# Handing on the local attention by half of the heads, one PSUM bank each

**Profiler page.** The page is one execution under the profiler, slowest core; times in us unless marked ns, Lnnn a source line. Parts: engine busy times, 40 slices in busy tenths (PEclk is TensorE's granted clock), DMA queues, the critical chain, the costliest instruction groups (busy, mean ns, idle before and its releaser), DMA issues.

```text
span 207.8 us, 4183 instructions; the slowest of 8 cores (203.1 to 207.8 us)
## 1 busy us (share of the span) xinstructions
PE 180.2 (87%) x1544; PEld 148.8 (72%) x1544; DVE 142.3 (68%) x439; ACT 121.0 (58%) x277; POOL 64.6 (31%) x74
## 2 busy tenths in 40 slices
PE   0397679997799998799998878898999999999994
PEld 0133456594587767678776666777999999999994
DVE  2278983776657885667885475669589999937522
ACT  2235754654667864677853795448654573586840
POOL 0275534260190324100518395101021007650000
PEclk9999996799999999999999999999999999999999
DMA  6999980020007302000020002800000000000001
GB/s 93 279 314 323 355 285 25 0 54 0 0 0 271 136 3 51 0 3 0 2 54 0 5 0 50 353 3 2 0 5 0 0 3 2 3 0 0 3 0 50
DMA packets 5394, 14.19 MB, mean 68 GB/s; under 512 B 461, under 2 KB 3327, under 8 KB 4991
## 3 DMA queue, kind: packets, MB, share of 16 engines
q1 hardware_dynamic: 4511, 7.66, 12.6%
q0 software_dynamic: 576, 5.68, 7.7%
q10 hardware_dynamic: 288, 0.59, 1.0%
HBM read 12.60 MB, written 0.26 MB: 62 GB/s over the span
## 4 chain that ended last, share of the span: by engine, by line
PE 71%; ACT 12%; DVE 10%; issue 3%; DMA 2%; POOL 0%; DVEq 0%; ACTq 0%
PE ps L909 59%; PE ps L916 6%; PE ps L912 5%; DVE ge L796 2%; DMA x<-x 2%; ACT qkT L507 2%; ACT bufB L516 1%; ACT ge L553 1%; DVE bufB L627 1%; ACT bufA L494 1%; DVE stats L654 1%; ACT bufB L512 1%; ACT bufC L524 1%; DVE xn L668 1%; DVE hT L784 1%
## 5 line engine op out<-in xcount | busy, mean ns | idle before, releaser
L380 POOL TENSOR_TENSOR bufA<-bufB,tab_sin 128x512 f32<-128x512 f32 x16 | 24.7, 1552 | 48.5 <-DVE bufB L627 24.7
L587 ACT ACTIVATE qkT<-ps,small 128x256 f32<-128x256 f32 x64 | 25.7, 473 | 9.4 <-PE ps L909 9.3
L909 PE MATMUL ps<-m_w,qkT 128*128 128x128 f32 x256 | 30.9, 276 | 0.0
L909 PEld LDWEIGHTS ps<-m_w,qkT 128*128 128x128 f32 x256 | 29.7, 192 | 0.2
L909 PE MATMUL ps<-x_hi,m_w_hi 128*128 128x256 f32 x64 | 20.2, 316 | 0.0
L909 PE MATMUL ps<-wqkv,hT 128*128 128x512 f32 x24 | 16.2, 824 | 2.6 <-ACT xT L477 2.6
L909 PE MATMUL ps<-x_hi,m_w_lo 128*128 128x256 f32 x64 | 17.9, 280 | 0.0
L909 PE MATMUL ps<-x_lo,m_w_hi 128*128 128x256 f32 x64 | 17.9, 280 | 0.0
L858 DVE SCALAR_TENSOR_TENSOR fast<-ps,comb,fast 128x128 f32<-128x128 f32 x32 | 9.6, 344 | 10.7 <-PE ps L909 10.5
L912 PE MATMUL ps<-ident,bufB 128*128 128x128 f32 x104 | 15.8, 287 | 1.3 <-DVE bufB L627 1.3
L909 PEld LDWEIGHTS ps<-qkT 64*128 64x128 f32 (+1 forms) x256 | 12.5, 166 | 5.4 <-issue 3.4
(11 more groups left out here) (201 smaller groups left out, 422.8 us busy)
## 6 DMA issues: line engine op xcount, KB each, us to landing
m_w_hi<-in_m_w POOLq DMA_DIRECT2D x1, 2048.0 KB, 17.9
m_w<-in_m_w SPq DMA_DIRECT2D x1, 2048.0 KB, 8.2
m_w<-in_m_w POOLq DMA_DIRECT2D x1, 2048.0 KB, 9.6
vmix<-v SPq DMA_DIRECT2D x8, 130.0 KB, 2.3
m_w<-in_wqkv SPq DMA_DIRECT2D x1, 768.0 KB, 14.7
wqkv_hi<-in_wqkv POOLq DMA_DIRECT2D x1, 768.0 KB, 12.0
m_w<-in_w SPq DMA_DIRECT2D x1, 684.0 KB, 13.1
w_hi<-in_w POOLq DMA_DIRECT2D x1, 684.0 KB, 10.7
```

Source lines behind the costliest of these rows:

```text
L380: return nc.gpsimd.tensor_tensor(bufA[:, j, hs].rearrange("p h (a n) -> p h a n", a=2), halves[:, :, ::-1], tab, ALU.mult)
L587: last = nc.scalar.activation(hbuf[:, s, a % 2, 2 * t + i, :], bank[:, 1 - t, S * i:S * (i + 1)], ACT.Relu, bias=m_b1[:, a, 2 * t + i:2 * ...
L909: return nc.tensor.matmul(out, a, b, start=start, stop=stop, skip_group_check=shared)
```

**Old kernel.**

| | before |
|---|---|
| time, median of 3 runs | 208.84 us (207.97 to 209.22) |
| profiled execution, its own time | 209.91 us |
| its span, slowest core (core 2) | 207.8 us (cores: 203.1 to 207.8) |
| PE busy | 180.2 us, 87% |
| PEld (weight loads, beside PE) | 148.8 us, 72% |
| DVE (VectorE) busy | 142.3 us, 68% |
| ACT (ScalarE) busy | 121.0 us, 58% |
| POOL (GpSimd) busy | 64.6 us, 31% |
| chain that ended last | PE 71%, ACT 12%, DVE 10%, issue 3%, DMA 2% |

**Computes.**

```python
h = shift_token(x)                       # second half of the channels from the token before
q, k, v = split(h @ wqkv)                # 8 heads of 64
q = l2norm(q) * qs;  k = l2norm(k) * ksc
q = q * cos * scale + rotate_half(q) * sin * scale
k = k * cos / scale + rotate_half(k) * sin / scale
# windows of 64 tokens; each looks at itself and at the window before it
sim = einsum('bhwid,bhwjd->bhwij', 8 * q, look_around(k))
sim = where((i < j) | (i > j + 64) | (j == -1), -max, sim)
o = softmax(sim) @ look_around(v)
x = x + o @ wo
h = layernorm(shift_token(x));  a, g = split(h @ w1 + b1)
x = x + (a * gelu(g)) @ w2 + b2
```

**Modification.** From the squares of the projections to the division, a beat now handles one half of the heads, which is one PSUM bank, and its semaphore counts halves. The beats turn (the transposes of the rotated queries and keys), max (formerly part of sim), exp, turn_p, pv and mean become four for each layer and sequence instead of two. The squares, the sums, the scaling and the rotation stay in one beat for a tile but run as two instructions with a signal after each. Half 0 of the first two is the queries, half 1 the keys; after the transposes, half h holds the heads 2i + h. The scores still wait for both halves, and so does the transposition of the output. The lists of turns of all four engines are new; that of TensorE is shown, the others are left out.

```diff
@@ -49,8 +49,10 @@
 
     return [(name, l, t) for name, t in (
         ("qk", 0), ("norm", 0), ("qk", 1), ("unit", 0), ("norm", 1), ("rot", 0), ("v", 0), ("unit", 1),
-        ("v", 1), ("rot", 1), ("turn", 0), ("sim", 0), ("turn", 1), ("exp", 0),  ("sim", 1),
-        ("exp", 1), ("turn_p", 0), ("pv", 0), ("turn_p", 1), ("mean", 0), ("pv", 1), ("turn_o", 0), ("mean", 1), ("turn_o", 1),
+        ("v", 1), ("rot", 1), ("turn", 0), ("turn", 1), ("sim", 0), ("max", 0), ("max", 1), ("turn", 2), ("turn", 3),
+        ("exp", 0), ("exp", 1), ("sim", 1), ("max", 2), ("max", 3), ("turn_p", 0), ("turn_p", 1), ("exp", 2), ("exp", 3),
+        ("pv", 0), ("pv", 1), ("mean", 0), ("mean", 1), ("turn_p", 2), ("turn_p", 3), ("turn_o", 0),
+        ("pv", 2), ("pv", 3), ("mean", 2), ("mean", 3), ("turn_o", 1),
         ("wo", 0), ("ln", 0),
         ("ln_out", 0), ("gate", 0), ("product", 0), ("down", 0))]
...
@@ -83,10 +85,10 @@
 TURNS = {
-    "PE": "aaaaaaaaabbbeaaaaaaaabbaabbbbbbaabbaaaaaaaffababaabbaffbbaabbaaaaaabbbbbgbbaagbababbaabggaabbaabbbbbbaaaaabbaabbabbabbaaabbabbabbbbpbpmmmmmbmmbmmmbbbmmmmbmbmmmqmmqnnnnmmmnnnnnnnmnnnnmmmnmmmnnnmnnnnmppppppppppppnnnnqqqqqqqqqqqqmmnnnppppnqqqqpqnnnpqmnabeemnwwwwwwwwwwwwwwww",
+    "PE": "aaaaabbaaaabaaeaaaaaaaaaaaaaaabbaaaaaaaaaaabbbbaaaafabbbbbfababbbbaabbbffbbbbabbbbbbbbbbbaabbbgbaaaabaaaaagbabaaaabbaaaaaaabaaaaaaaggaaaabbaaabbbbbbabbabbbbbababbbaabbbabbbbbbbbbbbbabbbabbppmmmmmbmmbmmmbbbmmmmbmbmmmqqmnnnnmnnnnnnnmmnnnmmmmmnnppppppppppppnnmmmnnnnmnnnnmqqqqqqqqqqqqnnnnnmmqqqqppppnpnnpqmqnabeemnwwwwwwwwwwwwwwww",
...
...
@@ -283,6 +285,14 @@
 
             return TILES * l + t + 1
 
+        def half(l, t, h):
+
+            return 2 * (TILES * l + t) + h + 1
+
+        def scaled(l, t, h):
+
+            return 3 * l + (2 + h if t else 1)
+
         def product(l, what):
             return len(MLP_PRODUCTS) * l + MLP_PRODUCTS.index(what) + 1
...
@@ -421,11 +431,12 @@
                     pool.wait_ge(gs["qc_ready"][s], a + 1)
 
                     pool.wait_ge(gs["qkn_ready"][s], unit(a, t))
-                    sin_part(a, s, t, 0)
+                    sin_part(a, s, t, 0).then_inc(gs["r_ready"][s], 1)
                 if name == "rot":
-                    pool.wait_ge(gs["qn_ready"][s], unit(a, t))
                     if t == 1:
-                        sin_part(a, s, t, 0)
+                        pool.wait_ge(gs["qn_ready"][s], scaled(a, t, 0))
+                        sin_part(a, s, t, 0).then_inc(gs["r_ready"][s], 1)
+                    pool.wait_ge(gs["qn_ready"][s], scaled(a, t, 1 if t else 0))
                     sin_part(a, s, t, 1).then_inc(gs["r_ready"][s], 1)
                 if name == "scores":
                     pool.wait_ge(gs["raw_ready"][s], t + 1)
...
@@ -490,9 +501,10 @@
-                    act.wait_ge(gs["qk_done"][s], unit(a, t))
-                    nc.scalar.activation(bufA[:, j].rearrange("p (a h) n -> p a (h n)", a=2),
-                                         bank[:, 2 * t:2 * t + 2, :], ACT.Square).then_inc(gs["qk_sq"][s], 1)
+                    for h in range(2):
+                        act.wait_ge(gs["qk_done"][s], half(a, t, h))
+                        nc.scalar.activation(bufA[:, j, HEADS * h:HEADS * (h + 1)].rearrange("p h n -> p (h n)"),
+                                             bank[:, 2 * t + h, :], ACT.Square).then_inc(gs["qk_sq"][s], 1)
                     if t == 0:
                         nc.scalar.copy(bufB[:, j, 0:HEADS].rearrange("p h n -> p (h n)"), bank[:, 2 * t, :]).then_inc(gs["qc_ready"][s], 1)
                 if name == "norm":
...
@@ -503,25 +515,28 @@
                     by_heads = bank[:, t, :].rearrange("p (h n) -> p h n", n=DIM_HEAD)
                     nc.scalar.copy(v[:, s, t, :, 0:DIM_HEAD], by_heads).then_inc(gs["v_ready"][s], 1)
                 if name == "turn":
-                    act.wait_ge(gs["qkT_done"][s], unit(a, t))
-                    nc.scalar.copy(qkT[:, s, :, tok(t)], bank[:, 2 * t:2 * t + 2, :].rearrange("p a (b n) -> p (a b) n", n=P)
+                    i, h = divmod(t, 2)
+                    act.wait_ge(gs["qkT_done"][s], half(a, i, h))
+                    nc.scalar.copy(qkT[:, s, 4 * h:4 * h + 4, tok(i)], bank[:, 2 * i + h, :].rearrange("p (b n) -> p b n", n=P)
                                    ).then_inc(gs["qkT_ready"][s], 1)
                 if name == "exp":
-                    act.wait_ge(gs["max_ready"][s], unit(a, t))
-                    if t == 1:
-                        last = nc.scalar.activation(bufB[:, j], bufA[:, j], ACT.Exp, scale=8.0)
+                    i, h = divmod(t, 2)
+                    j, rows = TILES * s + i, slice(HEADS * h, HEADS * (h + 1))
+                    act.wait_ge(gs["max_ready"][s], half(a, i, h))
+                    if i == 1:
+                        last = nc.scalar.activation(bufB[:, j, rows], bufA[:, j, rows], ACT.Exp, scale=8.0)
                     else:
-                        for h in range(HEADS):
-                            head = h // 4 + 2 * (h % 4)
+                        for k in range(4):
                             last = nc.scalar.activation(
-                                bufB[:, j].rearrange("p a b -> p (a b)")[:, h * P:(h + 1) * P],
-                                bank[:, 2 * t + h // 4, P * (h % 4):P * (h % 4) + P], ACT.Exp,
-                                scale=q_factor[:, j, head:head + 1],
-                                bias=ssq[:, j, 8 + h:9 + h])
+                                bufB[:, j, rows].rearrange("p a b -> p (a b)")[:, k * P:(k + 1) * P],
+                                bank[:, 2 * i + h, P * k:P * k + P], ACT.Exp,
+                                scale=q_factor[:, j, 2 * k + h:2 * k + h + 1],
+                                bias=ssq[:, j, 8 + 4 * h + k:9 + 4 * h + k])
                     last.then_inc(gs["p_ready"][s], 1)
                 if name == "turn_p":
-                    act.wait_ge(gs["pT_done"][s], unit(a, t))
-                    nc.scalar.copy(bufC[:, j].rearrange("p (a h) n -> p a (h n)", a=2), bank[:, 2 * t:2 * t + 2, :]
+                    i, h = divmod(t, 2)
+                    act.wait_ge(gs["pT_done"][s], half(a, i, h))
+                    nc.scalar.copy(bufC[:, TILES * s + i, HEADS * h:HEADS * (h + 1)].rearrange("p h n -> p (h n)"), bank[:, 2 * i + h, :]
                                    ).then_inc(gs["pT_ready"][s], 1)
                 if name == "turn_o":
                     act.wait_ge(gs["oT_done"][s], unit(a, t))
...
@@ -678,15 +693,9 @@
             def cos_part(l, s, t, part):
 
                 j = TILES * s + t
-                if t == 1:
-                    return vt(bufC[:, j].rearrange("p (a h) n -> p a h n", a=2), bufB[:, j].rearrange("p (a h) n -> p a h n", a=2),
-                              tab_cos[:, l, t].unsqueeze(2).to_broadcast([P, 2, HEADS, DIM_HEAD]), ALU.mult)
                 hs = slice(HEADS * part, HEADS * (part + 1))
                 return vt(bufC[:, j, hs], bufB[:, j, hs],
                           tab_cos[:, l, t, part].unsqueeze(1).to_broadcast([P, HEADS, DIM_HEAD]), ALU.mult)
-
-            def by_head(ap):
-                return ap.rearrange("p a b -> p (a b)").rearrange("p (h n) -> p h n", h=HEADS)
 
             def beat(s, name, a, t):
                 j, bank = TILES * s + t, ps[s]
...
@@ -738,47 +747,58 @@
                     dve.wait_ge(g["o0_done"], s + 1)
                     vt(res[:, js], bank[:, 3, 0:S].rearrange("p (t n) -> p t n", t=TILES), x0[:, js], ALU.add).then_inc(g["res_ready"], 1)
                 if name == "norm":
-                    dve.wait_ge(gs["qk_sq"][s], unit(a, t))
-                    link(nc.vector.tensor_reduce(qk_n[:, j], bufA[:, j], AX_X, ALU.add))
+                    for h in range(2):
+                        dve.wait_ge(gs["qk_sq"][s], half(a, t, h))
+                        hs = slice(HEADS * h, HEADS * (h + 1))
+                        last = nc.vector.tensor_reduce(qk_n[:, j, hs], bufA[:, j, hs], AX_X, ALU.add)
+                    link(last)
                     nc.vector.tensor_scalar(qk_n[:, j], qk_n[:, j], 1e-24, None, ALU.max).then_inc(gs["qkn_ready"][s], 1)
                     if t == 0:
                         dve.wait_ge(tab_ready, a + 1)
                         dve.wait_ge(gs["qc_ready"][s], a + 1)
-                        cos_part(a, s, t, 0)
+                        cos_part(a, s, t, 0).then_inc(gs["u_ready"][s], 1)
                 if name == "unit":
                     dve.wait_ge(gs["qkr_ready"][s], unit(a, t))
                     dve.wait_ge(gs["qkn_ready"][s], unit(a, t))
                     link(newton(ssq[:, j], qk_n[:, j], newt[:, j]))
                     if t == 1:
-                        vt(bufB[:, j], bank[:, 2:4, :].rearrange("p a (h n) -> p (a h) n", n=DIM_HEAD),
-                           ssq[:, j].unsqueeze(2).to_broadcast([P, 16, DIM_HEAD]), ALU.mult).then_inc(gs["qn_ready"][s], 1)
+                        for h in range(2):
```

(129 more changed lines are left out.)

**Effect.** Run time went down by 4.0%.

The changed kernel takes 200.48 us (median of 4 runs, 200.28 to 200.83), against 209.03 us before (4 runs, 207.97 to 209.22): ratio 0.9603, 95% interval 0.9566 to 0.9640. It is faster by 8.5 us. In some executions of any of these kernels one die runs at a lower clock throughout; the comparisons here leave those out.

The account below looks back on a forecast made before the run. The prediction took TensorE to bound the kernel: 208.8 us, less 2.5 for hand-overs and 1 for the maximum and exponential chain, plus 1.5 of added cost, gives 206.8 us, range 203.0 to 211.0 us.

Parts of the forecast that it names:

- TensorE bounds the kernel: In the two-layer attention TensorE is busy 7.6 to 9.7 of every 10 us, lacking only 0.3 us from 90 to 100 us.
- an early hand-over only helps where it stands still: TensorE's waits in the parts now halved: 3.0 us copied queries and keys, 1.3 divided output, 0.7 copied probabilities.
- what the halved hand-overs themselves save: Each exposed hand-over of a copy should lose 0.4 to 0.5 us; about 2.5 of 5.0 us of TensorE waits go.
- The shorter chain through maximum and exponential: Halves shorten the path through maximum and exponential by perhaps 0.5 us in each layer, 1 us more saved.
- the 5.0 us as the limit of the gain: TensorE's waits for copied queries and keys, divided output and copied probabilities, 5.0 us in all, of which about 2.5 go.
- 1 to 1.5 us of fixed cost on the path: Split instructions add some 5 us each on ScalarE and VectorE, mostly beside TensorE's work; 1 to 1.5 us on the path.
- The way to the other side: At a layer's start in-order TensorE waits out max and exp, 1 to 2 us lost twice; with fixed costs, 211.5 us.

**Why the prediction was wrong, and where it was right.**

**The main cause.** The kernel became faster by 8.5 us because the halves and the new order of turns came together. Neither gives anything by itself: the halves under the old turns took 210.1 us, whole tiles under the new turns 214.7 us, the kernel before 209.0 us and both together 200.5 us. The new turns put the other sequence's projections and transposes where TensorE waited for the MLP and the layer norm, and pull each attention together more tightly. With whole tiles that tight order waits on itself; with halves the next engine starts a half earlier, and the order works. Taking the early starts away under the new turns, with instructions and turns kept, cost 20.3 us, some 12 us of it at full clock (an estimate, spans times granted clock).

How TensorE's idle time is filled shows best behind the first output projection. TensorE before the change, core 6 (start, us, operation; idle time before it and its releaser in brackets):

```profile
46.72 0.42 PE L912 MATMUL ps<-ident,hT 128*128 128x128 f32 x2 [0.55 <-DVE hT L784]
...
47.82 1.14 PE L909 MATMUL ps<-yT,fast 64*128 64x256 f32 x8 [0.46 <-ACT yT L491]
50.11 0.44 PE L916 MATMUL ps<-ident,xn 128*128 128x128 f32 x2 [1.15 <-DVE xn L668]
```

and after:

```profile
44.01 0.42 PE L932 MATMUL ps<-ident,hT 128*128 128x128 f32 x2 [0.33 <-DVE hT L804]
44.29 1.10 PE L929 MATMUL ps<-wqkv,hT 128*128 128x512 f32 x2
45.22 0.60 PE L936 MATMUL ps<-ident,bufC 128*128 128x128 f32 x4
...
48.62 0.44 PE L936 MATMUL ps<-ident,xn 128*128 128x128 f32 x2 [0.41 <-DVE xn L683]
```

Before, TensorE waited 0.55 us for the stream, 0.46 us for the fast-weight queries and 1.15 us for the normalised rows of sequence 0. After, a value projection (wqkv, hT) and the transposes (bufC) of sequence 1 lie between, and 0.33 and 0.41 us are left.

**Right: TensorE bounds the kernel, and an early hand-over only helps where it stands still.** On core 7, at full clock in both kernels, the two attention blocks went from 117.4 to 110.7 us. TensorE was busy for 102.1 and 101.9 us of that, and its idle time fell from 15.4 to 8.8 us: the gain of 6.8 us there is all idle time but 0.2 us.

**Too high: what the halved hand-overs themselves save.** The prediction counted 5.0 us of waits at them and expected 2.5 us to go. On core 7 these waits were 3.0 us for the queries and keys, 1.4 for the divided output and 0.7 for the probabilities; after it they were 2.4, 0.5 and nothing, 2.2 us less. But the rotated queries and keys, handed on by halves too, now cost a wait of 1.1 us that was not there, so 1.1 us net is what the halved stages gave. And the halves without the new turns gave nothing: 210.1 us. The shorter chain through maximum and exponential was put at 1 us more; no run took that alone.

**Wrong, and the step that failed: the 5.0 us as the limit of the gain.** The prediction took from the waits only the rows whose own stage was halved, and treated the rest of the idle time as fixed. The new lists of turns entered its sum only as a danger. But the idle time behind the other stages was there to be filled. Of the 6.6 us of idle time that core 7 lost within the two blocks, some 5.7 us stood in waits for stages that nothing in the change splits, among them the gated product, the stream, the transposed input, the layer norms and the attention's transposed output. Over the whole span, waits for the gated product fell from 1.9 to 0.6 us, for the normalised rows from 2.0 to 1.5, for the stream from 1.8 to 1.1, for the attention's transposed output from 0.9 to 0.2. Whole tiles under the new turns show that for three of them the order does this: the gated product and the normalised rows at 0.6 us each and the attention's transposed output at 0.2 there, while with the halves under the old turns the first two stayed at 2.0 us each. The stream is another matter: 2.8 us with the order alone and 2.6 us with the halves alone, so its shorter wait needs both.

**Wrong: 1 to 1.5 us of fixed cost on the path.** The cost exists: a copy went from 1012 ns to 2 x 592, a maximum from 1220 to 2 x 684 ns. But VectorE's busy time rose by 4.2 us in all and ScalarE's by 1.6 us, where the estimate was some 5 us on each; two halves in a row overlap a little, so that the eight copies of queries and keys went only from 8.1 to 9.0 us of busy time. Under the new turns hardly any of it seems to lie on the path: whole tiles, and halves with every wait on the second one, come to 209.2 and 209.3 us of span at full clock, an estimate that spreads by 3 us over the cores. Under the old turns VectorE was busy 151.6 us, the wait for the divided output grew from 1.4 to 4.4 us, and the kernel was no faster than before. The traces show where most of that extra VectorE time comes from, and it is not the fixed price of an instruction. Of the 16 products with the cosine table, 7 took 1.2 to 1.8 us instead of 0.68, on each of the eight cores, and each of the 7 began while GpSimd was computing; in the changed kernel it was 1 of 16. By the mean durations (1050 and 751 ns against 684) that makes 5.9 us against 1.1 us.

**The way to the other side, and its condition.** The prediction named the danger that the probabilities' transposes of sequence 0 now stand ahead of sequence 1's projections, so that TensorE waits out maximum and exponential, and gave 211.5 us. With whole tiles this is what happens, and worse: 214.7 us, with 1.4 us of waits for the exponentials and 3.3 us for the copied probabilities. With halves and the new turns neither is in the list of core 7's waits.

**Missed: the clock.** On the profiled core of before, TensorE's clock was granted at about half from 34 to 38 us, and that core took 207.8 us where the median of the eight was 204.6 us; in the changed kernel the slowest core took 198.5 us against a median of 197.1 us. The time is that of the slowest core. At full clock the gain is 6.8 us: the six cores of before that ran at 0.999 or 1.000 have a median span of 203.9 us, and the median after is 197.1 us. That the remaining 1.7 us are due to fewer falls of the clock is inferred from the profiled executions, and no run isolates it.

Still open: which of the four lists of turns matters most, and which single move in them. Whole tiles were tried under one order only, that of the halves with each pair at its second half's place; an order fitted to whole tiles might do better than 214.7 us.

**What to carry to other kernels.**

Where several strands share in-order engines, the size of a hand-over and the order of the turns are one decision: test them together, since each alone can be worthless or harmful (here no difference and 2.5% slower, and 4% faster for both). The limit of what such a change may bring is all the idle time of the bounding engine in the stretch (here 15.4 us), not the waits at the hand-overs that are made finer (5.0 us). And a gap of TensorE may cost more than its length, through a lower clock behind it.

**What the runs showed of the hardware.**

- Time at the lower clock is paid for the most part when TensorE bounds the kernel: with the waits ahead of the scores on the second half, cores of the same execution took 209.7 us at a mean granted clock of 0.959 and 205.3 and 206.8 us at 0.983. By the clock alone the first would lose 5.1 us more than the others; it took 4.4 and 2.9 us longer.
- In that kernel, after a wait of 2.1 us and another of 1.6 us soon after, the clock stood at the lower level of 1.2 GHz up to 42 us, although TensorE had been busy throughout from 34 us. The Trainium skill, on the page "TensorE: Matmul & The Clock Gate", section "HAM oscillation — how this bites in real kernels", tells of the same in a kernel where the wait is for a DMA: the array is throttled again during the wait and the next matmuls start cold. The trace agrees that the clock falls around such waits, here on VectorE and ScalarE, with the granted clock at 0.50 in the windows from 30 to 42 us. It differs in that the first matmuls behind the wait were not cold: two groups of four transposes took 0.66 and 0.60 us, and only the third, 0.9 us after the wait, took 1.01 us.
- Splitting an instruction on 128 x 1024 elements into two of 512 cost 0.17 us on ScalarE (1012 to 2 x 592 ns) and 0.15 us on VectorE's maximum (1220 to 2 x 684 ns) by the mean durations. By busy time, which counts an overlap once, it was 0.11 us (8.1 to 9.0 us for eight) and 0.14 us (9.8 to 10.9 us).
- In every trace here a VectorE product that began while GpSimd was in the middle of an instruction took longer. The product with the cosine table (128 x 512) took 684 ns on average before, 751 ns in the changed kernel, and 1050 ns with the halves under the old turns (16.5 us in all, against 5.5 + 5.4 us before). In the profiled executions of all seven kernels, on all eight cores, every such product that took over 0.2 us longer than usual began while a GpSimd instruction ran, and all that began with 0.6 us or more of one left were slowed; those that began ahead of GpSimd's kept their time. Here two of them take 3.06 us instead of 1.3, beside GpSimd's two products with the sine table. No run took GpSimd's work away.

```profile
L641 DVE TENSOR_TENSOR bufC<-bufB,tab_cos 128x512 f32<-128x512 f32 x16 | 16.5, 1050 | 0.0
...
22.50 3.06 DVE L641 TENSOR_TENSOR bufC<-bufB,tab_cos 128x512 f32<-128x512 f32 x2
...
22.06 2.94 POOL L389 TENSOR_TENSOR bufA<-bufB,tab_sin 128x512 f32<-128x512 f32 x2 [2.17 <-DVE bufB L641]
```
